# Compact column factors spread by TensorE, first loads of x held to six chunks ahead, and loads issued one by one beside the column groups

## The chip, the cores and the metric

One NeuronCore of a Trainium2 chip runs the whole program. The metric is the device time of one execution in microseconds, median of several runs; lower is better.

## The reference

The input x has 16 channels M on a 1024 x 1024 grid (rows T, columns S), all float32. Two layers of the same form follow each other, each with its own weights:

```python
wI  = w + eye(16)
ret = einsum('MTS,MN->NTS', x, wI)
hq  = einsum('MTS,TIM->ITS', x, qw1);  ret += einsum('ITS,TIM->MTS', hq, qw2)
hk  = einsum('MTS,SIM->ITS', x, kw1);  ret += einsum('ITS,SIM->MTS', hk, kw2)
ret += x * qdd[row t, channel] + x * kdd[column s, channel]
```

I has two values. So each layer multiplies the 16 channels of a point by a 16 x 16 matrix that is a sum of one that depends on its row t (qw1, qw2, qdd) and one that depends on its column s (w, kw1, kw2, kdd).

## The kernel before

A partition holds one channel of one eighth of the columns (8 eighths x 16 channels = 128 partitions), and a block is 128 rows, so X is one block of x: 128 rows x 128 columns in each partition. There are 8 blocks (BLOCKS), of 16 chunks (CHUNKS) of 8 rows each. Each chunk is one load of 512 KB. RT[:, l] holds the row matrices of layer l for one block, RS[:, l] the column matrices of layer l for all columns. For use in a matmul, a compact 16 x 16 matrix is spread with a mask into a block-diagonal weight matrix: GpSimd makes WA (row matrices of layer 0 for T1, column matrices of layer 1 for S2), and GpSimd and VectorE make WB in turn (odd and even groups; column matrices of layer 0 for S1, row matrices of layer 1 for T2), each in a ring of 4 slots.

Per block there are four products, all by TensorE:
- T1 (line 644), by chunks of rows: Y = X times row matrices of layer 0. ScalarE copies PSUM to Y (L412).
- S1 (L662), by 16 groups of columns: X times column matrices of layer 0. VectorE adds the result to Y (L542), which closes layer 0.
- S2 (L681), by 16 groups, two groups behind S1: Y times column matrices of layer 1. ScalarE copies PSUM back into X (L422).
- T2 (L694), 32 groups of 4 rows, 2 per chunk: Y times row matrices of layer 1. VectorE adds X and writes OUT (L555), which is stored.

TensorE's order is fixed: T1 of block 0; then for each block a **column phase** (S1 and S2 interleaved) and a **row phase**, in which two T2 groups are followed by one T1 chunk of the next block. TensorE's program is written out in full for all blocks. X and Y have room for 3 more chunks (SLACK), so that chunks 0 to 2 of the next block can be loaded before the row phase; a row phase loads chunk o + 3 after the T2 of its chunk o.

All DMAs are issued in order by SP. At the start of a column phase SP issues three x loads of the next block, then eight loads that copy the row matrices of layer 1 from DRAM to the eight groups of 16 partitions (load_rows, L252, 128 KB each, 8 KB to a partition), and, once all T1 matrices are made, eight more for layer 0 of the next block. In the row phase SP stores chunks, loads x, and after chunk 11 (PROD_STORE) stores the next block's row matrices, which VectorE has computed (product_op), to DRAM in pieces of 64 bytes.

Before the first block the column matrices RS are computed. For layer 0, the factor kw2 is loaded compactly to 8 partitions (KR0) and spread by TensorE: eight fills (L627, `sel` selects the partition, 512 columns each) write all eight PSUM banks. VectorE multiplies each bank by kw1 (L512) and adds it to RS (L522); `right_done` counts the sums. For layer 1, sixteen loads of 128 KB bring kw2 already repeated to all 128 partitions (load_right, L238) into the slack of Y and X, and VectorE computes from SBUF (columns_of_layer1, L530 to L535). SP issues all x loads of block 0 in this stage without any wait between chunks 4 and 15.

Of the kernel before, what the change touches and what calls it, by code (L numbers as in the profile page):

```python
# [4 lines left out]
P = 128  # L5
CH = 16
T, S = 1024, 1024
HALVES = 2
# [34 lines left out]
PROD_STORE = 11  # L43
PARAMS = 2 * RANK * CH + CH
# [8 lines left out]
def cross_conv_kernel(nc, x, first_rows, row_params, col_left, col_right0, col_right1, w, products, out):  # L53
# [13 lines left out]
    with ctx:  # L67
# [3 lines left out]
        def sem(name):  # L71
            return ctx.enter_context(nc.semaphore(name))
# [29 lines left out]
        KR1 = [buf[:, PAIRS:ALL, :, :].rearrange("q a b c -> q (a b c)")[:, 0:RANK * SIDE * CH]  # L102
               .rearrange("q (i s n) -> q i s n", i=RANK, s=SIDE) for buf in (Y, X)]
# [20 lines left out]
        rs1_done = sem("rs1_done")  # L124
# [100 lines left out]
        def _(sp):  # L225
# [22 lines left out]

            def load_rows(place, l, first_row, rows, signal):
                src = products[bass.ds(place, 1), :, first_row:first_row + rows].rearrange("b c t n -> (b c) (t n)")  # L250
                for p in range(EIGHTHS):
                    sp.dma_start(RT[CH * p:CH * (p + 1), l, first_row:first_row + rows].rearrange("q t n -> q (t n)"),  # L252
                                 src).then_inc(signal, DMA)
# [43 lines left out]
            store_products(BLOCKS * LAYERS, PF[:, 0], first_stored)  # L297
            load_x(0, 1)
# [27 lines left out]
        def _(pool):  # L326
# [58 lines left out]
            pool.wait_ge(mask_ready, 3)  # L385
            pool.wait_ge(rt_first, DMA * EIGHTHS)
# [7 lines left out]
            pool.wait_ge(rs1_done, len(KR1))  # L394
            for g in range(SLOTS):
                if g % 2:
                    s1_matrices(0, g)
                s2_matrices(0, g)
# [51 lines left out]
        def _(dve):  # L450
# [53 lines left out]
            def unit_place(u):  # L504
                part, i = u // RANK, u % RANK
                return FILLED[u][:, :].rearrange("q (s n) -> q s n", n=CH), slice(QUARTER * part, QUARTER * (part + 1)), i

            def unit_product(u):

                bank, part, i = unit_place(u)  # L510
                dve.wait_ge(right_full, u + 1)
                nc.vector.tensor_tensor(bank, bank, KL[:, 0, i, part].unsqueeze(2).broadcast_to([P, QUARTER, CH]),  # L512
                                        ALU.mult).then_inc(unit_step, 1)

            def unit_sum(u):
                bank, part, i = unit_place(u)
                dve.wait_ge(unit_step, u + 1)

                dve.wait_ge(base_ready, CH)
                dve.wait_ge(right_done, u)  # L520
                at = RS[:, 0, part, :]
                nc.vector.tensor_tensor(at, bank, at, ALU.add).then_inc(right_done, 1)  # L522

            def columns_of_layer1(h):

                shape = [P, SIDE, CH]
                part = slice(SIDE * h, SIDE * (h + 1))
                dve.wait_ge(right_loaded[1 + h], DMA * EIGHTHS)
                for i in range(RANK):
                    chained(nc.vector.tensor_tensor(KR1[h][:, i], KL[:, 1, i, part].unsqueeze(2).broadcast_to(shape),  # L530
                                                    KR1[h][:, i], ALU.mult))
                chained(nc.vector.tensor_tensor(KR1[h][:, 0], KR1[h][:, 0], KR1[h][:, 1], ALU.add))

                dve.wait_ge(base_ready, LAYERS * CH)
                nc.vector.tensor_tensor(RS[:, 1, part, :], KR1[h][:, 0], RS[:, 1, part, :], ALU.add  # L535
                                        ).then_inc(rs1_done, 1)
# [49 lines left out]

            masks()
# [26 lines left out]
        def _(pe):  # L614
# [36 lines left out]
            def s1(k, g):  # L651
                pe.wait_ge(wb_odd if g % 2 else wb_even, wb_made(s1_groups(k) + g) + 1)
                if not (k == 0 and g < RING):
                    pe.wait_ge(b_done, s1_done(k) + S1_ADDS * (g - RING + 1))
                elif g == 0:

                    pe.wait_ge(right_done, UNITS)
# [116 lines left out]
```

## Time and profile before

| | us |
|---|---|
| median of 3 runs | 821.16 |
| lowest and highest | 814.57, 825.33 |
| profiled execution, its time | 824.33 |
| profiled execution, its span | 822.5 |
| TensorE busy | 699.4 |
| mean granted TensorE clock | 0.938 |

The span is the time from the first to the last instruction on the engines in the profile; some 2 us of the execution lie around it. A busy time is the time in which an engine has at least one instruction running. The granted clock is a share of 2.4 GHz. A row of a view by stretches has: start and end, length, then for TensorE's matmuls, its weight loads, VectorE, ScalarE and GpSimd the busy time and in brackets the instructions, then the granted clock, the DMA engines' busy share and GB/s. A row of a timeline has start, length, engine, line, operation, count, and in brackets the engine's idle time before it with what ended it. A row of waits has total, times and longest.

### The profile page before, as it was taken

How to read it: one execution, taken by the hardware profiler on the slowest of the kernel's cores; microseconds unless marked ns; L12 is line 12 of the kernel's file. 1: busy time of each engine (PE TensorE's matmuls, PEld its weight loads, DVE VectorE, ACT ScalarE, POOL GpSimd, SP SyncE). 2: the span in 40 equal slices, each digit the busy share in tenths (PEclk: the TensorE clock that was granted, in tenths of full speed). 3: DMA queues.
4: the chain of work that ended last, by engine and by line, in shares of the span. 5: the costliest groups of instructions: out<-in, count | busy, mean ns of one | idle time of the engine just before them, and what ended most of it. 6: DMA issues, size and time to landing. Idle time of an engine off the chain costs nothing.

```text
span 822.5 us, 42184 instructions
## 1 busy us (share of the span) xinstructions
PE 699.4 (85%) x18448; PEld 650.2 (79%) x18448; DVE 534.2 (65%) x801; ACT 393.3 (48%) x673; POOL 519.9 (63%) x456
## 2 busy tenths in 40 slices
PE   7365999779898799978999589985999979998997
PEld 2355989778898788868888588885988869897987
DVE  5462967467675667646776467654866557666978
ACT  6242963249332683336733366332853349433930
POOL 2263877548575686756777467672876648776843
PEclk9676999989899999988999889998999979999999
DMA  7996049960779409892199903988048960789037
GB/s 168 219 319 97 4 139 350 285 174 4 259 258 318 113 4 333 291 271 51 56 353 273 261 7 102 335 261 248 5 157 322 292 175 4 268 311 234 5 129 282
DMA packets 78566, 159.08 MB, mean 193 GB/s; under 512 B 42048, under 2 KB 43072, under 8 KB 76224
## 3 DMA queue, kind: packets, MB, share of 16 engines
q1 hardware_dynamic: 78408, 156.59, 61.6%
q8 instruction: 146, 2.39, 1.2%
q14 instruction: 12, 0.10, 0.0%
HBM read 87.22 MB, written 69.34 MB: 190 GB/s over the span
## 4 chain that ended last, share of the span: by engine, by line
PE 47%; issue 16%; DMA 10%; POOL 8%; ACT 7%; SPq 6%; DVE 6%; ACTq 0%; DVEq 0%; POOLq 0%
PE PB L694 15%; PE PA L644 12%; PE PB L662 10%; PE PA L681 10%; DMA X<-in_x_dram 9%; ACT X L422 6%; POOL WA L204 4%; DVE OUT L555 3%; SPq L247 2%; POOL WB L212 2%; DVE WB L212 2%; POOL WB L204 1%; SPq L238 1%; SPq L252 1%; SPq L227 1%
## 5 line engine op out<-in xcount | busy, mean ns | idle before, releaser
L412 ACT ACTIVATE Y<-PA 128x512 f32<-128x512 f32 (+1 forms) x256 | 146.2, 630 | 291.4 <-PE PA L644 291.4
L422 ACT ACTIVATE X<-PA 64x512 f32 (+3 forms) x384 | 233.4, 608 | 99.4 <-PE PA L681 90.5
L694 PE MATMUL PB<-Y,WB 128*128 128x128 f32 x2048 | 266.9, 282 | 3.3 <-issue 3.2
L555 DVE TENSOR_TENSOR OUT<-PB,X 128x512 f32<-128x512 f32 x256 | 173.3, 685 | 144.4 <-PE PB L694 101.4
L694 PEld LDWEIGHTS PB<-Y,WB 128*128 128x128 f32 x2048 | 242.9, 189 | 14.0 <-issue 5.2
L542 DVE TENSOR_TENSOR Y<-PB,Y 128x512 f32 (+1 forms) x256 | 164.7, 687 | 118.5 <-PE PB L662 112.3
L212 POOL TENSOR_TENSOR WB<-RT,mask 128x512 f32<-128x512 f32 x128 | 160.6, 1255 | 99.8 <-PE PB L694 98.5
L644 PE MATMUL PA<-X,WA 64*64 64x64 f32 x8192 | 164.1, 231 | 57.6 <-issue 30.4
L644 PEld LDWEIGHTS PA<-X,WA 64*64 64x64 f32 x8192 | 145.2, 143 | 77.0 <-issue 35.2
L204 POOL TENSOR_TENSOR WA<-RS,mask 128x512 f32<-128x512 f32 x128 | 134.5, 1050 | 106.0 <-PE PA L681 72.7
L681 PE MATMUL PA<-Y,WA 64*64 64x128 f32 x4096 | 170.6, 283 | 31.0 <-issue 26.9
L662 PE MATMUL PB<-X,WB 64*64 64x128 f32 x4096 | 173.7, 291 | 21.1 <-issue 16.5
L204 POOL TENSOR_TENSOR WA<-RT,mask 128x512 f32<-128x512 f32 x128 | 145.7, 1140 | 57.3 <-PE PA L644 34.8
L681 PEld LDWEIGHTS PA<-Y,WA 64*64 64x64 f32 x4096 | 147.0, 138 | 37.9 <-issue 30.1
L662 PEld LDWEIGHTS PB<-X,WB 64*64 64x64 f32 x4096 | 152.4, 144 | 26.0 <-issue 25.6
L204 POOL TENSOR_TENSOR WB<-RS,mask 128x512 f32<-128x512 f32 x64 | 84.8, 1325 | 31.8 <-PE PB L662 20.5
L212 DVE TENSOR_TENSOR WB<-RT,mask 128x512 f32<-128x512 f32 x128 | 104.4, 815 | 0.0
L204 DVE TENSOR_TENSOR WB<-RS,mask 128x512 f32<-128x512 f32 x64 | 62.2, 974 | 0.0
L493 DVE TENSOR_TENSOR PROD<-QP 128x256 f32<-128x256 f32 x32 | 20.7, 652 | 11.2 <-DMA QP<-in_rows_dram 11.2
L429 ACT ACTIVATE RS<-RT,delta 128x128 f32<-128x128 f32 x32 | 12.5, 573 | 4.9 <-DVE RT L591 4.9
L627 PE MATMUL PA<-OUT,RT 8*128 8x512 f32 x8 | 7.2, 1072 | 5.8 <-DMA OUT<-in_right_dram 5.8
L497 DVE TENSOR_TENSOR PROD<-PROD 128x256 f32<-128x256 f32 x16 | 10.3, 646 | 0.1
(30 smaller groups left out, 48.5 us busy)
## 6 DMA issues: line engine op xcount, KB each, us to landing
X<-in_x_dram SPq DMA_DIRECT2D x128, 512.0 KB, 5.9
out_dram<-OUT SPq DMA_DIRECT2D x128, 512.0 KB, 4.4
RT<-products SPq DMA_DIRECT2D x120, 128.0 KB, 7.7
products<-PROD SPq DMA_DIRECT2D x16, 128.0 KB, 7.2
Y<-in_right_dram SPq DMA_DIRECT2D x8, 128.0 KB, 8.2
X<-in_right_dram SPq DMA_DIRECT2D x8, 128.0 KB, 11.5
RT<-products SPq DMA_DIRECT2D x8, 96.0 KB, 4.6
QP<-in_rows_dram SPq DMA_DIRECT2D x8, 80.0 KB, 3.9
```

The lines of the kernel that those rows point to most:

```text
L204: engine.tensor_tensor(dst.rearrange("q (t a n) -> q t a n", t=CHUNK, a=PARTS), r, m, ALU.mult).then_inc(ready, 1)
L212: engine.tensor_tensor(dst.rearrange("q (t p n) -> q t p n", t=FEW, p=EIGHTHS), r, m, ALU.mult).then_inc(ready, 1)
L247: sp.dma_start(products[bass.ds(place, 1)].rearrange("b c t n -> (b t) c n"), src).then_inc(signal, DMA)
L412: nc.scalar.activation(rows_of(Y, k, j)[:, :, WIDE * h:WIDE * (h + 1), :].rearrange("q a s c -> q a c s"), PA[HALVES * (j % RING) + h][:, ...
L422: nc.scalar.activation(columns_of(block_of(X, k), dst, WIDE * i + NARROW * g), by_columns(PA[HALVES * (g % RING) + i][src, :]), ACT.Copy). ...
L493: nc.vector.tensor_tensor(prod[:, n], q1.unsqueeze(2).broadcast_to(shape), q2.unsqueeze(1).broadcast_to(shape), ALU.mult).then_inc(prod_st ...
L542: nc.vector.tensor_tensor(at, by_columns(PB[HALVES * (g % RING) + h][:, :]), at, ALU.add).then_inc(b_done, 1)
L555: nc.vector.tensor_tensor(rows(OUT[:, o % OUT_SLOTS]), PB[g % SLOTS][:, :].rearrange("q (a c s) -> q a c s", a=FEW2, c=PAIR), rows(rows_of ...
L644: last = nc.tensor.matmul(PA[HALVES * (j % RING) + h][part(o), WIDE * r:WIDE * (r + 1)], matrix(WA[:, j % SLOTS], h, r), rows_of(X, k, j)[ ...
L662: last = nc.tensor.matmul(PB[HALVES * (g % RING) + h][part(o), ROWS * v:ROWS * (v + 1)] .rearrange("q (a c) -> q a c", c=PAIR), matrix(WB[ ...
L681: last = nc.tensor.matmul(PA[HALVES * (g % RING) + i][part(h ^ i), ROWS * v:ROWS * (v + 1)] .rearrange("q (a c) -> q a c", c=PAIR), matrix ...
L694: last = nc.tensor.matmul(PB[g % SLOTS][:, COLS * r:COLS * (r + 1)], WB[:, g % SLOTS, P * r:P * (r + 1)], rows_of(Y, k, t2_chunk(o))[:, (i ...
```

## The change

1. Layer 1's factor kw2 is loaded compactly, like layer 0's: two loads of 128 KB to 8 partitions (KR1), in place of sixteen. Eight more fills on TensorE spread it, each behind one of T1's chunks 3 to 10 of block 0, using the four PB banks in turn. VectorE does the same product and sum for them (units 8 to 15). columns_of_layer1 and `rs1_done` are gone; their waits are for `right_done` = 16.
2. TensorE starts with 12 matmuls on zeros (warm_up); GpSimd's first spread waits for them, since their operands lie in WA.
3. In the start-up, the loads of x chunks 6 to 15 each wait until T1 has done chunk j - 6.
4. In a column phase SP issues one part of layer 1's row matrices at each of groups 0 to 7, one part of layer 0's at each of groups 5 to 12, and an x chunk at groups 9, 11 and 13. Each such step waits until VectorE has added the groups before it.

```diff
+RT0_FROM = 5
+X_AT = (9, 11, 13)
+X_AHEAD = 6
+FILL_FROM = 3
+WARM = 12
...
-        KR1 = [buf[:, PAIRS:ALL, :, :].rearrange("q a b c -> q (a b c)")[:, 0:RANK * SIDE * CH]
-               .rearrange("q (i s n) -> q i s n", i=RANK, s=SIDE) for buf in (Y, X)]
+        KR1 = [buf[0:EIGHTHS, PAIRS:ALL, :, :].rearrange("q a b c -> q (a b c)")[:, 0:RANK * SIDE * CH]
+               for buf in (Y, X)]
...
+        def unit_bank(u):
+
+            return FILLED[u] if u < UNITS else PB[u % len(PB)]
...
-            def load_right(h):
-
-                for p in range(EIGHTHS):
-                    sp.dma_start(KR1[h][CH * p:CH * (p + 1)].rearrange("q i s n -> q (i s n)"),
-                                 col_right1[h, p:p + 1].broadcast_to([CH, RANK * SIDE * CH])
-                                 ).then_inc(right_loaded[1 + h], DMA)
...
             def s_phase(k, more):
-                if more:
-                    if not first(k):
-                        sp.wait_ge(b_done, s1_done(k))
-                    else:
-                        sp.wait_ge(rs1_done, len(KR1))
-                    for j in range(SLACK):
-                        load_x(k + 1, j)
+
                 sp.wait_ge(prod_stored, DMA * LAYERS * (k + 1))
                 if first(k):
-                    sp.wait_ge(right_done, UNITS)
-                    sp.wait_ge(rs1_done, len(KR1))
+
+                    sp.wait_ge(right_done, LAYERS * UNITS)
                 else:
 
                     for made in (wb_even, wb_odd):
                         sp.wait_ge(made, wb_made(t2_groups(k - 1) + T2_GROUPS))
-                load_rows(LAYERS * k + 1, 1, 0, ROWS, rt_loaded[1])
-                if more:
-
-                    sp.wait_ge(wa_ready, s2_groups(k))
-                    load_rows(LAYERS * k, 0, 0, ROWS, rt_loaded[0])
+
+                sp.wait_ge(wa_ready, s2_groups(k))
+                for g in range(GROUPS):
+                    rt1, rt0 = g < EIGHTHS, more and RT0_FROM <= g < RT0_FROM + EIGHTHS
+                    slack = more and g in X_AT
+                    if g and (rt1 or rt0 or slack):
+                        sp.wait_ge(b_done, s1_done(k) + S1_ADDS * g)
+                    elif not g and not first(k):
+                        sp.wait_ge(b_done, t2_done(k - 1) + T2_GROUPS)
+                    if rt1:
+                        load_part(LAYERS * k + 1, 1, g, 0, ROWS, rt_loaded[1])
+                    if rt0:
+                        load_part(LAYERS * k, 0, g - RT0_FROM, 0, ROWS, rt_loaded[0])
+                    if slack:
+                        load_x(k + 1, X_AT.index(g))
...
             store_products(BLOCKS * LAYERS, PF[:, 0], first_stored)
+            for h in range(len(KR1)):
+                sp.dma_start(KR1[h], col_right1[h]).then_inc(right_loaded[1 + h], DMA)
...
-            for h in range(len(KR1)):
-                load_right(h)
             load_q(0)
             for j in range(4, CHUNKS):
+                if j >= X_AHEAD:
+                    sp.wait_ge(a_full, j - X_AHEAD + 1)
                 load_x(0, j)
...
+            for u in range(UNITS, LAYERS * UNITS):
+                unit_product(u)
+                unit_sum(u)
             for n in range(LAYERS * PROD_OPS):
                 product_op(0, n // PROD_OPS, n % PROD_OPS)
-            for h in range(len(KR1)):
-                columns_of_layer1(h)
...
+            def warm_up():
+
+                pe.wait_ge(zeros_ready, 1)
+                for turn in range(WARM):
+                    last = nc.tensor.matmul(PB[RING * HALVES - 1][:, 0:P], WA[:, 0, 0:P], WA[:, 0, P:2 * P],
+                                            start=True, stop=True)
+                last.then_inc(warmed, 1)
+
             def fill(u):
 
-                nc.tensor.matmul(FILLED[u][:, :], sel[0:EIGHTHS], KR0[:, BANK * u:BANK * (u + 1)],
-                                 start=True, stop=True).then_inc(right_full, 1)
+                if u < UNITS:
+                    pe.wait_ge(right_loaded[0], DMA)
+                    values = KR0[:, BANK * u:BANK * (u + 1)]
+                else:
+                    h, at = (u - UNITS) // (UNITS // 2), BANK * ((u - UNITS) % (UNITS // 2))
+                    pe.wait_ge(right_loaded[1 + h], DMA)
+                    pe.wait_ge(right_done, u - len(PB) + 1)
+                    values = KR1[h][:, at:at + BANK]
+                nc.tensor.matmul(unit_bank(u)[:, :], sel[0:EIGHTHS], values, start=True, stop=True
+                                 ).then_inc(right_full, 1)
...
+            warm_up()
             pe.wait_ge(sel_ready, 1)
-            pe.wait_ge(right_loaded[0], DMA)
             for u in range(UNITS):
                 fill(u)
             for j in range(CHUNKS):
                 t1(0, j)
+                if 0 <= j - FILL_FROM < UNITS:
+                    fill(UNITS + j - FILL_FROM)
```

## Rows read from the trace of the kernel before

**Rows 1.** The page: span, DMA queue of instructions (packets, MB), chain of waits by engine.

```profile
span 822.5 us, 42184 instructions
...
q8 instruction: 146, 2.39, 1.2%
...
PE 47%; issue 16%; DMA 10%; POOL 8%; ACT 7%; SPq 6%; DVE 6%; ACTq 0%; DVEq 0%; POOLq 0%
```

**Rows 2.** Column phases as stretches: 0, 3, last, and the sum of 1 to 6.

```profile
74.60:109.80 35.20, 33.24 (x1038) 31.12 (x1030) 29.32 (x40) 27.75 (x46) 27.68 (x24) 0.95 0.02 5
...
358.50:401.30 42.80, 34.05 (x1025) 32.54 (x1017) 28.04 (x40) 27.82 (x46) 27.57 (x24) 0.89 0.42 97
...
752.50:787.10 34.60, 31.26 (x1023) 29.30 (x1013) 28.32 (x40) 27.75 (x46) 24.05 (x21) 1.00 0.22 47
...
sum 251.95, PE 205.09 PEld 196.06 DVE 167.23 ACT 166.88 POOL 163.21; mean PE 34.18 PEld 32.68 DVE 27.87 ACT 27.81 POOL 27.20
```

**Rows 3.** TensorE's waits in column phase 3, the longest.

```profile
PE PB L662 <- issue: 7.6, 2, 5.9
```

**Rows 4.** DMA queues in 262.25 to 276 us, then q8 in 276 to 302.4.

```profile
q1 hardware_dynamic: 1065, 4.11, 101.8%
q8 instruction: 2, 0.03, 1.0%
...
q8 instruction: 6, 0.10, 1.5%
```

**Rows 5.** Row phase 0 as a stretch, and TensorE's longest wait of row phase 1.

```profile
109.80:165.00 55.20, 50.98 (x1288) 47.71 (x1292) 34.47 (x56) 19.67 (x35) 36.75 (x32) 0.99 0.87 291
...
PE PA L644 <- issue: 2.7, 1, 2.7
```

**Rows 6.** Timeline of TensorE in the start-up: the first fills, then T1.

```profile
5.83 7.16 PE L627 MATMUL PA<-OUT,RT 8*128 8x512 f32 x8 [5.83 <-DMA OUT<-in_right_dram]
...
19.75 4.71 PE L644 MATMUL PA<-X,WA 64*64 64x64 f32 x192
...
32.07 1.76 PE L644 MATMUL PA<-X,WA 64*64 64x64 f32 x51 [6.83 <-issue]
38.99 1.99 PE L644 MATMUL PA<-X,WA 64*64 64x64 f32 x64 [5.16 <-DMA X<-in_x_dram]
...
47.50 3.62 PE L644 MATMUL PA<-X,WA 64*64 64x64 f32 x127 [2.56 <-issue]
...
63.65 3.06 PE L644 MATMUL PA<-X,WA 64*64 64x64 f32 x127 [3.52 <-issue]
73.10 1.86 PE L644 MATMUL PA<-X,WA 64*64 64x64 f32 x57 [6.39 <-issue]
```

**Rows 7.** Groups of instructions in 0 to 75 us: count, busy, mean ns, idle.

```profile
L644 PE MATMUL PA<-X,WA 64*64 64x64 f32 x1024 | 26.8, 280 | 28.4 <-issue 22.3 <-DMA X<-in_x_dram 5.4 <-POOL WA L204 0.7
...
L512 DVE TENSOR_TENSOR PB<-PB,RT 128x512 f32<-128x512 f32 x4 | 2.8, 699 | 1.7 <-PE PB L627 1.7
```

**Rows 8.** Two stretches of the start-up.

```profile
25.00:30.00 5.00, 0.25 (x13) 0.11 (x6) 1.66 (x2) 0.68 (x2) 1.10 (x1) 0.69 1.05 154
...
40.00:45.00 5.00, 4.73 (x177) 4.30 (x171) 4.89 (x5) 2.72 (x5) 3.15 (x3) 0.60 1.03 410
```

**Rows 9.** Timeline, end of column phase 0 and start of row phase 0.

```profile
98.08 1.29 DVE L542 TENSOR_TENSOR Y<-PB,Y 128x512 f32<-128x512 f32 x2
...
104.39 1.04 POOL L204 TENSOR_TENSOR WA<-RT,mask 128x512 f32<-128x512 f32 x1 [0.39 <-PE PA L681]
...
109.73 2.08 PE L694 MATMUL PB<-Y,WB 128*128 128x128 f32 x16
111.74 1.17 PE L644 MATMUL PA<-X,WA 64*64 64x64 f32 x64
```

**Rows 10.** DMA issues over the span: KB each, median us from issue to landing.

```profile
RT<-products SPq DMA_DIRECT2D x120, 128.0 KB, 7.7
...
RT<-products SPq DMA_DIRECT2D x8, 32.0 KB, 1.9
```

More of the change, by code:

```diff
@@ L123, in cross_conv_kernel @@
         right_done = sem("right_done")
-        rs1_done = sem("rs1_done")
+        zeros_ready = sem("zeros_ready")
+        warmed = sem("warmed")
         dve_step = sem("dve_step")
@@ L247, in store_products, with load_part @@
                 sp.dma_start(products[bass.ds(place, 1)].rearrange("b c t n -> (b t) c n"), src).then_inc(signal, DMA)
+            def load_part(place, l, p, first_row, rows, signal):
+                sp.dma_start(RT[CH * p:CH * (p + 1), l, first_row:first_row + rows].rearrange("q t n -> q (t n)"),
+                             products[bass.ds(place, 1), :, first_row:first_row + rows]
+                             .rearrange("b c t n -> (b c) (t n)")).then_inc(signal, DMA)
             def load_rows(place, l, first_row, rows, signal):
-                src = products[bass.ds(place, 1), :, first_row:first_row + rows].rearrange("b c t n -> (b c) (t n)")
                 for p in range(EIGHTHS):
-                    sp.dma_start(RT[CH * p:CH * (p + 1), l, first_row:first_row + rows].rearrange("q t n -> q (t n)"),
-                                 src).then_inc(signal, DMA)
+                    load_part(place, l, p, first_row, rows, signal)
             def s_phase(k, more):
-                if more:
-                    if not first(k):
-                        sp.wait_ge(b_done, s1_done(k))
-                    else:
-                        sp.wait_ge(rs1_done, len(KR1))
-                    for j in range(SLACK):
-                        load_x(k + 1, j)
                 sp.wait_ge(prod_stored, DMA * LAYERS * (k + 1))
                 if first(k):
-                    sp.wait_ge(right_done, UNITS)
-                    sp.wait_ge(rs1_done, len(KR1))
+                    sp.wait_ge(right_done, LAYERS * UNITS)
                 else:
@@ L385, in _ @@
             pool.wait_ge(mask_ready, 3)
+            pool.wait_ge(warmed, 1)
             pool.wait_ge(rt_first, DMA * EIGHTHS)
@@ L393, in _ @@
             pool.wait_ge(right_done, UNITS)
-            pool.wait_ge(rs1_done, len(KR1))
+            for g in range(1, SLOTS, 2):
+                s1_matrices(0, g)
+            pool.wait_ge(right_done, LAYERS * UNITS)
             for g in range(SLOTS):
-                if g % 2:
-                    s1_matrices(0, g)
                 s2_matrices(0, g)
@@ L504, in unit_place @@
             def unit_place(u):
-                part, i = u // RANK, u % RANK
-                return FILLED[u][:, :].rearrange("q (s n) -> q s n", n=CH), slice(QUARTER * part, QUARTER * (part + 1)), i
+                l, part, i = u // UNITS, u % UNITS // RANK, u % RANK
+                return unit_bank(u)[:, :].rearrange("q (s n) -> q s n", n=CH), l, slice(QUARTER * part, QUARTER * (part + 1)), i
             def unit_product(u):
-                bank, part, i = unit_place(u)
+                bank, l, part, i = unit_place(u)
                 dve.wait_ge(right_full, u + 1)
-                nc.vector.tensor_tensor(bank, bank, KL[:, 0, i, part].unsqueeze(2).broadcast_to([P, QUARTER, CH]),
+                nc.vector.tensor_tensor(bank, bank, KL[:, l, i, part].unsqueeze(2).broadcast_to([P, QUARTER, CH]),
                                         ALU.mult).then_inc(unit_step, 1)
             def unit_sum(u):
-                bank, part, i = unit_place(u)
+                bank, l, part, i = unit_place(u)
                 dve.wait_ge(unit_step, u + 1)
-                dve.wait_ge(base_ready, CH)
+                dve.wait_ge(base_ready, CH * (l + 1))
                 dve.wait_ge(right_done, u)
-                at = RS[:, 0, part, :]
+                at = RS[:, l, part, :]
                 nc.vector.tensor_tensor(at, bank, at, ALU.add).then_inc(right_done, 1)
[L524 to L536, printed above, removed]
             def add_columns(k, g):
@@ L585, in t_phase @@
                         product_op(k + 1, n // PROD_OPS, n % PROD_OPS)
+            nc.vector.memset(WA[:, 0, 0:2 * P], 0.0).then_inc(zeros_ready, 1)
             masks()
@@ L655, in s1 @@
                 elif g == 0:
-                    pe.wait_ge(right_done, UNITS)
+                    pe.wait_ge(right_done, LAYERS * UNITS)
                 for turn in range(NARROW):
@@ L751 @@
     left = _np.stack(left, axis=3)
-    right0 = right[0].reshape(EIGHTHS, QUARTERS, QUARTER, RANK, CH).transpose(0, 1, 3, 2, 4)
-    right1 = right[1].reshape(EIGHTHS, 2, SIDE, RANK, CH).transpose(1, 0, 3, 2, 4)
+    right0, right1 = (r.reshape(EIGHTHS, QUARTERS, QUARTER, RANK, CH).transpose(0, 1, 3, 2, 4) for r in right)
+    right1 = right1.reshape(EIGHTHS, 2, RANK * SIDE * CH).transpose(1, 0, 2)
     weights = _np.stack([par['w'][l].reshape(CH, CH) for l in range(LAYERS)], axis=1)
@@ L761 @@
               "in_right0_dram": right0.reshape(EIGHTHS, RANK * COLS * CH),
-              "in_right1_dram": right1.reshape(2, EIGHTHS, RANK * SIDE * CH),
+              "in_right1_dram": right1,
               "in_w_dram": weights.reshape(CH, LAYERS * CH)}
```

## Prediction

> **What bounds the kernel now.** I read the page first [rows 1]: TensorE leads the chain of waits with 47%, but "issue", idle time for which the chain names no other engine, holds 16% of it. So TensorE is the bound where it runs, and the question is where it stands still. The stretches answer it: eight column phases (s1 and s2, 16 groups each), eight row phases (t2 with the next block's t1), and a start-up of 74.6 us before the first column phase.
>
> Column phase 0 takes 35.20 us and the last 34.60, but the six between take 251.95 together, 42.0 each, with TensorE busy 34.2 in the mean [rows 2]. What differs is the DMA share: 0.02 in phase 0, 0.22 in the last, 0.42 in phase 3, one of the six. In phase 0 TensorE idles 2 us in all; in phase 3 "issue" alone makes 7.6 in two stalls, one of 5.9 [rows 3]. The DMA view of phase 2 shows what happens then [rows 4]. The instruction queue q8 brought 2 packets of 16 KB in the first 13.75 us, while q1, loaded to 101.8%, worked off the burst that SP issued at the phase's start (3 loads of x, 16 of RT); in the next 26.4 us it brought 6. I read the stalls as TensorE out of instructions: 256 of them fill one such packet, if the 2.39 MB that q8 moved are spread over the page's 42184 instructions, and two steps of a column phase (64 matmuls and 64 weight loads each) use just that many.
>
> A row phase keeps q1 at 0.87 of share and 291 GB/s and still takes 55.2 us, nearly all of it busy [rows 5]; no change is made there. Its own stalls of "issue" are 0 to 2.7 us (row phase 1 has the 2.7 [rows 5]), so a steady stream hurts little and a burst much.
>
> Start-up: T1 of block 0 runs from 19.75 to 74.55, 54.8 us, of which TensorE is busy 26.8 and idle 22.3 by "issue" and 5.4 by x [rows 6, 7]. The stretches show two kinds of saturation: 25 to 30 us has a full share but 154 GB/s (the right factors), 40 to 45 us 410 GB/s (x alone) [rows 8].
>
> **The change part by part.** The sum is against the profiled execution's own 824.33 us (span 822.5), 0.4% over the median of 821.16.
>
> *Column phases, the six middle ones.* The 16 RT loads and 3 of x no longer stand in a burst but are released one or two at a time by the add of a group. The same bytes then come over some 27 us instead of 13. Floor: the phases without a burst, 34.9 in the mean of phase 0 and the last, so 251.95 - 6 x 34.9 = 42.5 us at most. Against it stands what a trickle still costs TensorE. It was not shown here; nearest are the row phases, 0 to 2.7 us at twice the DMA share [rows 5], and I take 0.8 a phase: 4.8. **Gain 37.7**; bounds 42.5, and 21 if each phase still takes 38.5 (half of the excess stays).
>
> Does any load come too late? Phase 0 serves as the clock [rows 9]. The last RT part of layer 0 is released by 12 groups added (99.4), and POOL makes its first matrix from it at 104.39: 5.0 us. TensorE takes that matrix only at 111.74, another 6.3 us after it is made. Landing is 1.9 us (32 KB loads) to 7.7 (128 KB in a burst) [rows 10], plus half a microsecond of issue, so POOL waits 0 to 3.2 us under a cover of 6.3: nothing. Layer 1's last part is released by 7 groups and wanted by DVE after group 12, five groups or some 11 us on: nothing. The last x load goes out at 13 groups, some 17 us ahead of its T1. SP now waits inside the phase, but nothing else of SP's is due until the row phase's first store, and all its waits here are for groups that precede it.
>
> The Trainium skill ("DMA: Bandwidth & Descriptors", Bandwidth) asks for DMAs of 1 MiB and more and puts a fixed cost of some 2 us on each, which speaks against loads issued singly. Their number and size stay as they were here, and by its price (an estimate, 2.3 us for 128 KB) each lands inside the margins above; no run here shows it yet.
>
> *Last and first column phase.* The last has only the 8 loads of layer 1, and TensorE idles 3.3 of its 34.6 us [rows 2], most of it at group borders; 0.5 gained. Phase 0 receives the loads that used to lie before it; TensorE had begun it at the lower clock (0.95 over the phase), and after a denser T1 it should not. 0, bounds -1.5 and +1.5.
>
> *Start-up.* Removed: 16 loads of right factors, 2 MB at some 155 GB/s [rows 8], 13 us of all DMA engines; in their place two loads of 128 KB. Moved out: 3 x and 16 RT loads that lay over T1's last two stalls, 3.52 and 6.39 us [rows 6]. Removed from DVE: 8 operations of 1024 columns, replaced by 8 products and 8 sums of some 0.70 us each [rows 7], 11 us from about 27 on, hidden beside T1. Added to TensorE: 12 warm-up matmuls and 8 fills. A fill now is two records of 0.90 us for 512 columns (7.16 us for 8), against 0.13 for the 128 columns of t2 [rows 6, 9], 0.52 for 512: they ran at the lower level, 1.2 GHz, all 14 us of them, though the stretch's row says 1.00. The warm-up is 24 records of some 0.22 us, 5.3 us from about 1 on, so it ends 0.5 us past the landing of the right factor at 5.8. If the fills then run at the upper level they end at 14.6, and VectorE's last two sums of the banks T1 needs put its start at about 16 (an estimate); if not, at 20.3. As the old fills never raised the clock by themselves, I take it half: 17.5.
>
> T1 in itself: busy 26.8, at 1.17 a chunk [rows 9] 18.7; I take 23. Fills between chunks: 8 x 1.04 at the upper clock to 1.8 at the lower, 8.3 to 14, part of it in time that TensorE would have stood idle: 8.5. Idle: the stall that x alone made, 2.56 [rows 6], and one more like it stay, since loads six chunks ahead are still 3 MB; the 6.83 (right factors), 5.16 (x behind them), 3.52 and 6.39 go: 5. Sum 36.5, so phase 0 begins at 54 instead of 74.6: **gain 20.5**. Best case: 16 + 18.7 + 8.3 + 4 = 47; worst: 20.3 + 26.8 + 14 + 2 = 63, or gains of 27.5 and 11.5. The product stores (2 of 128 KB in 64-byte pieces) are issued after the last x and before phase 0's first RT part, whose matrix is wanted 26 us later: covered.
>
> *Sum.* 824.3 - 37.7 - 0.5 - 20.5 = 765.6 in the profile's terms; times 821.16/824.33, **763 us**.
>
> **Rivals.**
> A: the trickle hurts as much as half of the burst. For it: phases 0 and last had not only less in a burst but less altogether. Against: row phases bear 291 GB/s. Gain of 21 in place of 37.7: 779.
> B: T1 of the start-up stays slow. A fill between chunks occupies 8 rows of the array, the fills before did not lift the clock in 14 us, and the fetch of instructions lags while x runs at 410 GB/s. T1 then is bound by these: gain 11.5 or a little less, 773; with A 788.
> C: the stalls are not the DMA queue's doing. They would stay in the column phases, only the start-up gains: 824.3 - 20.5 = 803.8, so 801. Against: the uneven packets of q8 [rows 4]. The Trainium skill ("DMA: Bandwidth & Descriptors", Queues, rings and completion order) says that a DMA engine goes round its queues packet by packet. By that rule a code fetch waits for one packet of data at most, however long the queue, and spreading the loads gives nothing. Its view of the queues is what this rival takes; the two stalls under a full q1 speak against it.
> D, slower: a load released late lands late, at every column phase. DVE's add after group 12 waits for all 8 parts of layer 1, and behind it the adds that release SP's next loads; TensorE's s1 of two groups on waits for DVE. It decides from a landing of 11 us, against 7.7 in the burst; to outweigh the gains (58.7, and 16.4 for 2% more) it needs 75/7 = 10.7 us a phase beyond the margin, landings near 22 us. Time then 840. Against it: the burst has its 19 loads queued at once, a trickle two.
>
> **How the numbers follow.** Forecast, both gains near their size: 0.62. A or B alone: 0.22. A and B: 0.06. C: 0.06. D or another loss beyond 2%: 0.02, a loss or gain within 2% 0.02. The range runs from 746 (both best cases, and 3 us from phase 0 and row phases) to 787 (nearly A and B). 2%, 16.4 us, is about what a measurement of this kernel can tell from none, as its three runs lie 1.3% apart. Under 804.7 lie the forecast, A, B and most of C: 0.93 faster; 0.05 within; 0.02 slower.
>
> **What would show it.** Right: middle column phases of 35 to 36 us with granted clock near 1.00, issue stalls under 1.5 us each, and DMA share even over the first three quarters; q8 packets about every 4 us. First s1 matmul at 50 to 58 us, no x wait above 2 us in T1, fills under 0.6 us a record at least at the beginning. Row phases unchanged, the wait for the last x chunk (1 to 4.5 us) and the product stores ahead of it still there. Wrong: issue stalls in column phases beside single loads (A, C), fill records at 0.9 us and T1 at 1.9 us a chunk (B), DVE waiting for RT behind group 12 (D).

## The result, and the profile after

The changed kernel takes **792.62 us** (median of 10 runs, 788.91 to 800.46) against 823.36 for the kernel before in 10 runs: ratio 0.9635, 95% interval 0.9595 to 0.9676. It is faster, but by 30.7 us where 58.7 were forecast, and 792.6 lies above the range of 746 to 787. The times below are medians of all runs of a kernel, while the ratios leave out runs of a slower state, more than 1.5% above the fastest of the same kernel: among them five of the ten of the kernel with the burst put back, and one of 1325.55 us of the changed kernel's repeat.

The profiled execution has a span of 792.9 us, 29.6 less than before. Its column phases 0, 1, 3 and last as stretches, and the sum of phases 1 to 6 (same columns as [rows 2]):

```profile
64.46:103.15 38.69, 33.04 (x1039) 30.86 (x1029) 30.38 (x42) 27.94 (x47) 28.25 (x26) 0.96 0.47 107
157.45:197.50 40.05, 32.78 (x1039) 30.93 (x1029) 26.18 (x40) 27.66 (x46) 25.91 (x24) 0.96 0.40 107
344.74:383.95 39.21, 31.50 (x1037) 29.22 (x1028) 29.29 (x40) 27.61 (x46) 25.68 (x25) 1.00 0.41 114
719.61:757.38 37.77, 31.83 (x1036) 29.39 (x1028) 25.85 (x40) 27.59 (x46) 22.51 (x22) 1.00 0.16 52
...
sum 230.55, PE 192.23 PEld 179.35 DVE 167.28 ACT 166.07 POOL 160.60; mean PE 32.04 PEld 29.89 DVE 27.88 ACT 27.68 POOL 26.77
```

Against [rows 2], the six middle phases fell from 251.95 to 230.55 us, and phase 0 and the last rose, from 35.20 to 38.69 and from 34.60 to 37.77. Of the 21.4 us that the six gained, 12.9 are busy time of TensorE (205.09 before, 192.23 now) and only 8.5 are idle time (46.9 before, 38.3 now). The instructions are the same; what changed is the granted clock, 0.88 to 0.93 in the six phases before and 0.96 to 1.00 now. So the phases with long stalls paid twice, once in idle time and once in the lower clock that the trace shows in them. Laid out by stage, the 29.6 us are:

| stage | before | after | gain | forecast |
|---|---|---|---|---|
| start-up, to the first column phase | 74.6 | 64.5 | 10.1 | 20.5 |
| column phases 1 to 6 | 251.95 | 230.55 | 21.4 | 37.7 |
| column phase 0 | 35.2 | 38.7 | -3.5 | 0 |
| last column phase | 34.6 | 37.8 | -3.2 | 0.5 |
| row phases 0 to 6 | 390.8 | 385.9 | 4.9 | 0 |
| last row phase | 35.4 | 35.5 | -0.1 | 0 |

TensorE's timeline in the start-up, which answers to [rows 6]:

```profile
6.45 4.09 PE L645 MATMUL PA<-OUT,RT 8*128 8x512 f32 x8
10.34 7.03 PE L645 MATMUL PB<-OUT,RT 8*128 8x512 f32 x8
17.30 5.17 PE L662 MATMUL PA<-X,WA 64*64 64x64 f32 x181
25.81 2.39 PE L662 MATMUL PA<-X,WA 64*64 64x64 f32 x75 [3.34 <-issue]
28.13 2.07 PE L645 MATMUL PB<-Y,RT 8*128 8x512 f32 x2
30.13 1.99 PE L662 MATMUL PA<-X,WA 64*64 64x64 f32 x64
32.04 2.07 PE L645 MATMUL PB<-Y,RT 8*128 8x512 f32 x2
34.04 1.99 PE L662 MATMUL PA<-X,WA 64*64 64x64 f32 x64
...
57.52 4.52 PE L662 MATMUL PA<-X,WA 64*64 64x64 f32 x192
```

The warm-up works on the first four fills (4.09 us for 8 records) and is spent after them (7.03 for the next 8, as before). From 28 us on, T1's chunks and the new fills alternate with no gap between them, at 3.9 us a pair: 1.99 a chunk, where row phases need 1.17 [rows 9], and 2.07 a fill. The stretch says the same:

```profile
28.10:57.60 29.50, 29.50 (x469) 16.61 (x471) 9.73 (x14) 9.06 (x16) 8.31 (x8) 0.50 0.45 146
57.60:64.40 6.80, 6.38 (x316) 6.27 (x320) 6.63 (x9) 4.05 (x8) 4.71 (x5) 0.76 0.02 6
```

TensorE is busy 29.50 of 29.50 us at a granted clock of 0.50, the lower level. Behind the last fill, T1's chunks stand alone: the granted clock is 0.50 up to 60 us and 1.00 from 61 on, 0.76 over this stretch. The stalls that the change aimed at are gone, and a full TensorE at half its clock stands in their place.

The waits of TensorE over the whole span, of the changed kernel (name, total, times, longest):

```profile
PE PB L680 <- issue: 20.0, 21, 2.1
PE PA L662 <- issue: 16.0, 13, 3.3
PE PA L699 <- issue: 14.7, 21, 2.2
PE PA L662 <- DMA X<-in_x_dram: 13.1, 11, 3.4
```

The long stalls of column phases ([rows 3]: 5.9 us) are no more; 42 short ones of S1 and S2 (L680 and L699), the longest 2.2 us, make 34.7 us together. And the DMA queues in column phase 2, 251.77 to 264 us, then 264 to 290:

```profile
q1 hardware_dynamic: 401, 1.59, 42.7%
q8 instruction: 3, 0.05, 1.7%
...
q8 instruction: 6, 0.10, 1.9%
```

Instruction packets now come every 4.1 us in the first part and every 4.3 in the second, where [rows 4] has one in 6.9 and then one in 4.4. So the delay of packets beside the burst is gone. These intervals don't say how fast packets could come, since a phase needs the same number however long it lasts: 9 in the 38.28 us of this phase, and 9 in the 34.15 us of the same phase of the kernel with small loads (below).

### The profile page after: what moved, and what is told of

It reads as the page before. It is cut to its first block, busy times and chain, and to the rows that moved or that the text cites. A ratio compares the mean times of both kernels' runs of the same rounds, so it can differ in the third digit from the quotient of the medians.

```text
span 792.9 us, 42340 instructions
## 1 busy us (share of the span) xinstructions
PE 706.1 (89%) x18488; PEld 642.2 (81%) x18488; DVE 529.9 (67%) x810; ACT 392.9 (50%) x673; POOL 509.4 (64%) x456
## 3 DMA queue, kind: packets, MB, share of 16 engines
q8 instruction: 146, 2.39, 1.3%
## 4 chain that ended last, share of the span: by engine, by line
PE 53%; issue 15%; POOL 11%; DVE 7%; DMA 7%; SPq 3%; ACT 3%; DVEq 0%; POOLq 0%; ACTq 0%
PE PB L712 17%; PE PA L662 14%; PE PB L680 9%; PE PA L699 9%; POOL WA L210 6%; DMA X<-in_x_dram 6%; POOL WB L218 3%; PE PB L645 3%; DVE OUT L555 3%; ACT X L436 2%; SPq L250 2%; POOL WB L210 2%; DVE WB L218 2%; DVE Y L542 2%; DMA RT<-products 1%
## 5 line engine op out<-in xcount | busy, mean ns | idle before, releaser
L218 POOL TENSOR_TENSOR WB<-RT,mask 128x512 f32<-128x512 f32 x128 | 156.5, 1223 | 104.7 <-PE PB L712 98.2
L662 PE MATMUL PA<-X,WA 64*64 64x64 f32 x8192 | 166.3, 231 | 29.6 <-issue 16.0
L210 POOL TENSOR_TENSOR WA<-RT,mask 128x512 f32<-128x512 f32 x128 | 141.2, 1107 | 72.3 <-PE PA L662 37.1
L680 PE MATMUL PB<-X,WB 64*64 64x128 f32 x4096 | 161.0, 276 | 28.9 <-issue 20.0
L699 PE MATMUL PA<-Y,WA 64*64 64x128 f32 x4096 | 160.3, 273 | 21.0 <-issue 14.7
L680 PEld LDWEIGHTS PB<-X,WB 64*64 64x64 f32 x4096 | 136.3, 134 | 38.4 <-issue 38.4
L699 PEld LDWEIGHTS PA<-Y,WA 64*64 64x64 f32 x4096 | 136.7, 132 | 27.6 <-issue 19.0
L210 POOL TENSOR_TENSOR WB<-RS,mask 128x512 f32<-128x512 f32 x64 | 81.1, 1268 | 31.5 <-PE PB L680 18.8
L218 DVE TENSOR_TENSOR WB<-RT,mask 128x512 f32<-128x512 f32 x128 | 100.4, 784 | 0.0
L210 DVE TENSOR_TENSOR WB<-RS,mask 128x512 f32<-128x512 f32 x64 | 58.9, 922 | 0.0
L526 DVE TENSOR_TENSOR PB<-PB,RT 128x512 f32<-128x512 f32 x12 | 8.4, 697 | 25.2 <-PE PB L645 25.2
L507 DVE TENSOR_TENSOR PROD<-QP 128x256 f32<-128x256 f32 x32 | 21.4, 675 | 0.0
```

Source lines behind the costliest of these rows:

```text
L210: engine.tensor_tensor(dst.rearrange("q (t a n) -> q t a n", t=CHUNK, a=PARTS), r, m, ALU.mult).then_inc(ready, 1)
L218: engine.tensor_tensor(dst.rearrange("q (t p n) -> q t p n", t=FEW, p=EIGHTHS), r, m, ALU.mult).then_inc(ready, 1)
L507: nc.vector.tensor_tensor(prod[:, n], q1.unsqueeze(2).broadcast_to(shape), q2.unsqueeze(1).broadcast_to(shape), ALU.mult).then_inc(prod_st ...
L662: last = nc.tensor.matmul(PA[HALVES * (j % RING) + h][part(o), WIDE * r:WIDE * (r + 1)], matrix(WA[:, j % SLOTS], h, r), rows_of(X, k, j)[ ...
L680: last = nc.tensor.matmul(PB[HALVES * (g % RING) + h][part(o), ROWS * v:ROWS * (v + 1)] .rearrange("q (a c) -> q a c", c=PAIR), matrix(WB[ ...
L699: last = nc.tensor.matmul(PA[HALVES * (g % RING) + i][part(h ^ i), ROWS * v:ROWS * (v + 1)] .rearrange("q (a c) -> q a c", c=PAIR), matrix ...
```

## Experiments

Each ratio is against the kernel before on the same chip. "Changed kernel" means the one predicted.

**The two parts alone.** The burst put back into the changed kernel:

```diff
-                for g in range(GROUPS): ... load_part / load_x beside group g
+                for j in range(SLACK):
+                    load_x(k + 1, j)
+                ...
+                load_rows(LAYERS * k + 1, 1, 0, ROWS, rt_loaded[1])
+                load_rows(LAYERS * k, 0, 0, ROWS, rt_loaded[0])
```

> The changed kernel with the burst of loads at each column phase's start put back; only the start-up is changed. If the two parts of the change add up as the two traces suggest, the first column phase starts at 64 to 65 us as in the changed kernel, the six middle column phases take 252 us together again, and phase 0, which now gets the burst that used to lie over T1, takes 40 to 42 us in place of 35: 0 to 6 us faster than before. Rival: the start-up gain of the changed kernel came from the loads moved out of it by the column part as well, so the start-up alone is worth 10 us or more.

Measured: 830.92 us, ratio 1.0073 (0.9988 to 1.0157): no gain at all. The first column phase starts at 65.3, 9.3 us earlier, the six middle ones take 252.3 together as expected, and column phase 0, which now has the burst to itself, takes 45.30 in place of 35.20:

```profile
65.33:110.63 45.30, 33.51 (x1041) 30.91 (x1030) 30.52 (x42) 27.98 (x48) 27.88 (x26) 0.96 0.47 92
```

This kernel does not keep the burst where the kernel before had it. SP issues the product stores only at 66.35 us, after a wait of 13.5 us for VectorE's products, which stand behind the new products and sums, and the burst follows them. From SP's timeline here, then in the kernel before:

```profile
69.12 1.38 SPq L237 DMA_DIRECT2D X<-in_x_dram  x3
71.16 8.74 SPq L253 DMA_DIRECT2D RT<-products  x16
...
54.79 2.41 SPq L227 DMA_DIRECT2D X<-in_x_dram  x3
57.47 8.39 SPq L252 DMA_DIRECT2D RT<-products  x16
```

So the burst left the start-up here too, and this run can't tell what the start-up edits gain with the burst still over T1.

The column part in the kernel before (its start-up with all sixteen loads and without warm-up, fills or limit):

> The kernel before with only the column phases' loads released group by group. If the parts add up: the six middle column phases take 230 us together, phase 0 38 to 39, the last 37 to 38; the start-up loses the loads that lay over T1's last chunks (stalls of 3.5 and 6.4 us) and ends at 65 to 68 in place of 74.6, although nothing in it is changed. Time 20 to 27 us faster than before. Rival: the start-up still ends at 74, and the gain is only 16.

Measured: 788.25 us, ratio 0.9591 (0.9468 to 0.9714): not to be told from the whole change, and more than the 20 to 27 us expected. Its first column phase starts at 64.7, as in the changed kernel, with phase 0 at 37.33 and the six at 223.5. So the loads moved out of the start-up give its 10 us without the start-up edits, and with them there is no more. What the edits take away and what they add cancel: from T1's start at about 19 us to the first column phase, TensorE here is busy 25.9 us and idle 19.8, and in the changed kernel, from 17.3 us, busy 43.4 and idle 3.8.

**What holds the clock down.** Fills of the changed kernel that contract over 128 rows, the added ones zero. GpSimd clears the two buffers, and their loads follow x chunk 3:

```diff
-                nc.tensor.matmul(unit_bank(u)[:, :], sel[0:EIGHTHS], values, ...
+                    values, pick = KR1[h][:, at:at + BANK], sel     # 128 partitions
+                nc.tensor.matmul(unit_bank(u)[:, :], pick, values, ...
...
+            for h in range(len(KR1)):
+                nc.gpsimd.memset(KR1[h], 0.0).then_inc(cleared, 1)
```

> The changed kernel with one thing different: the eight fills between T1's chunks contract over all 128 rows (119 and more of them zeros in both operands) instead of 8. Theory F, that the 8-row fills held TensorE's clock at its lower level: T1 chunks take 1.2 us and fills 1.0 instead of 1.9 and 2.0, the granted clock from 28 to 57 us is mostly 1.00, and the first column phase starts at 50 to 55 us in place of 64.5: 10 to 14 us faster than the changed kernel. Rival G, that the pace of 3.9 us a chunk comes from the lockstep with VectorE and ScalarE or from the code fetch: no change, start at 64 to 65.

Measured: 781.50 us, ratio 0.9485 (0.9372 to 0.9598). The first column phase starts at 54.65 us, 9.8 earlier than in the changed kernel. TensorE's timeline of this kernel:

```profile
25.30 1.48 PE L666 MATMUL PA<-X,WA 64*64 64x64 f32 x75 [2.83 <-issue]
26.71 2.07 PE L649 MATMUL PB<-Y,RT 128*128 128x512 f32 x2
28.72 1.52 PE L666 MATMUL PA<-X,WA 64*64 64x64 f32 x50
31.42 0.46 PE L666 MATMUL PA<-X,WA 64*64 64x64 f32 x14 [1.18 <-issue]
31.81 1.13 PE L649 MATMUL PB<-Y,RT 128*128 128x512 f32 x2
32.87 1.17 PE L666 MATMUL PA<-X,WA 64*64 64x64 f32 x64
33.97 1.12 PE L649 MATMUL PB<-Y,RT 128*128 128x512 f32 x2
```

From the second of these fills on (31.81 us), fills and chunks take 1.12 and 1.17 us, and the stretch from 27.5 us to the first column phase has a granted clock of 0.94:

```profile
27.50:54.60 27.10, 22.96 (x780) 15.46 (x782) 18.27 (x24) 12.74 (x23) 14.50 (x14) 0.94 0.57 198
```

Theory F stands: nothing but the rows of the fills was changed in TensorE's work, and the pace went from 3.9 to 2.15 us a pair. Rival G falls. One thing the rows of the fills can't explain: the 75 matmuls at 25.30, ahead of any of these fills, went at the upper level too (1.48 us, against 2.39 for the same 75 in the changed kernel), and the first fill and the chunk behind it at the lower again. What made this difference was not tried. But it doesn't carry the result: in the eight profiles with 8-row fills between the chunks, TensorE's granted clock was 0.50 from 35 to 55 us in each, and in the three with 128-row fills it was 1.00 from 35 to 45.

The changed kernel without the warm-up:

```diff
-            warm_up()
-            pool.wait_ge(warmed, 1)
```

> The changed kernel without the twelve warm-up matmuls. If they do what the first four fills of the changed kernel suggest (0.43 us a record against 0.85 to 0.88), all eight first fills take 1.7 us again, T1 starts at 19 to 20 us in place of 17.3, and the first column phase at 66 to 67: 2 us, less than can be told in the time. Rival: T1's start hangs on VectorE's sums or on the first matrix, and T1 starts at 17 to 18 without the warm-up too.

Measured: 796.40 us, ratio 0.9625 (0.9509 to 0.9741). All 16 records of the first fills are slow and T1 starts at 19.08 in place of 17.30; the first column phase starts at 66.5. The warm-up is worth 1.8 to 2 us, below what the times can tell.

```profile
5.16 7.16 PE L642 MATMUL PA<-OUT,RT 8*128 8x512 f32 x8 [5.16 <-DMA OUT<-in_right_dram]
12.12 7.03 PE L642 MATMUL PB<-OUT,RT 8*128 8x512 f32 x8
19.08 3.16 PE L659 MATMUL PA<-X,WA 64*64 64x64 f32 x108
```

And without the six-chunk limit:

```diff
-                if j >= X_AHEAD:
-                    sp.wait_ge(a_full, j - X_AHEAD + 1)
```

> The changed kernel without the six-chunk limit on the first loads of x. If T1 of the start-up is bound by TensorE at its lower clock with fills between (3.9 us a chunk), x is there in any case and the limit is worth nothing: first column phase at 64 to 66 us, time within 0.5% of the changed kernel. Rival: the limit keeps the instruction fetch free; without it T1 has stalls of 2 to 3 us every two chunks again and the column phase starts at 70 or later, 6 us or more slower than the changed kernel.

Measured: 795.90 us, ratio 0.9672 (0.9575 to 0.9769); first column phase at 66.5 us against 64.5. At the pace that the fills set, the limit is worth 2 us at most in the stage, and nothing that the times can tell.

**What the column phases still pay for.** The changed kernel with the x loads of column phases shrunk, which leaves out most of x in chunks 0 to 2 of block 2 and all later ones:

```diff
+                            sp.dma_start(rows_of(X, k + 1, j)...[:, 0:CH], x[...][:, 0:CH])   # k >= 1
```

> The changed kernel, but from block 2 on the three x loads in a column phase bring only 16 of 4096 bytes x4 per partition (x of these chunks is left out, the rest is as it was). Theory X, that each 512 KB load holds the instruction fetch up by 1 to 1.7 us while the 128 KB ones cost next to nothing: column phases 1 to 5 take 34.5 to 35.5 us in place of 37.5 to 40, 13 to 20 us less in all. Rival R, that the RT parts or the group-by-group waits cost as well: not under 36.5 us a phase, 5 to 8 us less in all.

Measured: 784.31 us, ratio 0.9537 (0.9433 to 0.9641); phases 1 to 6 take 218.7 together, 36.4 each. That is between the two expectations and nearer the second.

```profile
sum 218.66, PE 193.45 PEld 181.64 DVE 167.68 ACT 166.39 POOL 162.16; mean PE 32.24 PEld 30.27 DVE 27.95 ACT 27.73 POOL 27.03
```

Then with the RT loads shrunk too, which leaves out most of the row matrices as well:

```diff
+                    few = ROWS if first(k) else 2
+                        load_part(LAYERS * k + 1, 1, g, 0, few, rt_loaded[1])
```

> The changed kernel, but from block 1 on every load of a column phase is shrunk: RT parts to 2 of 128 rows, x loads to 16 elements a partition (the rest of these is left out); number, place and waits of the loads as before. Theory L, that the data of single loads holds up the instruction fetch: column phases 1 to 6 fall to 34.5 to 35.5 us each, 207 to 213 together, and the last to 34.5 to 35.5. Rival W, that the waits of SP and the order of the loads cost, not their bytes: 218 to 230 together as in the changed kernel and with small x loads, and the last at 36 to 38.

Measured: 776.29 us, ratio 0.9369 (0.9272 to 0.9466). Phases 1 to 6 as the first and the last of the six, and their sum:

```profile
162.26:196.04 33.78, 32.46 (x1034) 30.91 (x1029) 28.07 (x40) 27.98 (x47) 27.91 (x24) 0.96 0.05 11
...
615.80:649.68 33.88, 32.57 (x1038) 30.75 (x1028) 28.11 (x40) 27.73 (x46) 27.51 (x24) 0.95 0.08 24
sum 202.73, PE 190.70 PEld 180.63 DVE 170.24 ACT 166.61 POOL 165.46; mean PE 31.78 PEld 30.10 DVE 28.37 ACT 27.77 POOL 27.58
```

TensorE's waits by "issue" in S1 and S2 over its span:

```profile
PE PB L687 <- issue: 8.9, 11, 2.1
...
PE PA L706 <- issue: 2.2, 7, 0.8
```

11.1 us are left of 34.7, most of them in phase 0, whose loads are whole. In phase 3 alone, the changed kernel and then this one:

```profile
PE PB L680 <- issue: 5.5, 6, 1.3
...
PE PB L687 <- issue: 0.4, 2, 0.2
```

And the queues in phase 2, the changed kernel (38.28 us) and then this one (34.15 us):

```profile
q1 hardware_dynamic: 1129, 4.34, 41.7%
q8 instruction: 9, 0.15, 1.8%
...
q1 hardware_dynamic: 1088, 0.58, 5.6%
q8 instruction: 9, 0.15, 1.8%
```

With the same number of loads at the same places behind the same waits, but hardly any bytes, a phase takes 33.8 us: SP's waits cost nothing, and the data of the loads cost 4.6 us a phase (38.4 less 33.8; 3.4 by the repeat of the changed kernel, below). The RT loads cost more of it (36.4 less 33.8, 2.7) than the x loads (2.0, and nothing clear of the scatter). What goes with the bytes is "issue" time of TensorE; its waits for VectorE and GpSimd in the six phases stay (11.8 us in the changed kernel, 9.8 here). So rival W falls, and of Theory L the first half is shown: the data is what costs. That it costs by holding up the instruction fetch is the reading that fits "issue" and the late packets of [rows 4], but no run here changed the fetch by itself.

The last phase (36.2) did not fall below 35.5 as expected, nor did any kernel with this instruction stream bring it under 34.4; a stall of 1.7 us at its first group recurs in the profiles of the changed kernel, the one with small x loads and the one with full rows. What makes it was not tried.

Do the cut or the shape of the loads matter? The x loads as four of 32 partitions each, one at each of groups 4 to 15:

```diff
-                        load_x(k + 1, X_AT.index(g))
+                        load_x_quarter(k + 1, g - X_FROM)      # X_FROM = 4
```

> The changed kernel with the three x loads of a column phase cut into four loads of 128 KB each (32 partitions), one at each of groups 4 to 15. Theory X, that one load of 512 KB holds the fetch up for longer than its share: column phases 1 to 6 fall to 36 to 37 us each, 6 to 12 us less in all. Rival B, that the bytes count and not how they are cut: the stalls are smaller but more, 225 to 232 us together as in the changed kernel.

Measured: 802.85 us, ratio 0.9727 (0.9661 to 0.9792), phases 1 to 6 232.5 together: no gain, rather a loss, so Theory X falls. The RT loads cut by rows over all 128 partitions (in the kernel of the next paragraph):

```diff
-                        load_part(LAYERS * k + 1, 1, g, 0, ROWS, rt_loaded[1])
+                        load_slice(LAYERS * k + 1, 1, g, rt_loaded[1])     # 16 rows, 128 partitions
```

> The kernel with full-row fills and late product stores, and each RT load of a column phase cut the other way: 16 rows of the block for all 128 partitions (1 KB each) in place of all 128 rows for 16 partitions (8 KB each). Bytes, number and moments are the same. The 8 KB pieces ran at some 160 GB/s, the 4 KB ones of x at 410. Theory P, that the fetch waits for as long as the DMA engines are busy, and the narrow loads keep them busy the longest: column phases 1 to 6 fall from 228 to 208 to 218 us together, the time from 773 to 757 to 767. Rival B, that only the bytes count: 224 to 232 together and no change of the time.

Measured: 775.40 us, ratio 0.9388 (0.9309 to 0.9467), phases 1 to 6 230.7 together against 228.3: no change. But this does not decide against Theory P, because the edit hardly shortened what P blames: by the DMA shares of the six phases, the engines were busy about 96 us of them here and about 104 without the edit (both are estimates, share times length). Nor do the quartered x loads decide it: they raised that time from about 93 to 118 us, and the phases took 232.5 us where two profiles of the changed kernel took 230.6 and 223.3. In both kernels the bytes stayed, and so did the cost within the scatter; the small loads took away bytes and busy time of the DMA engines together. Which of the two TensorE pays for is open.

**A version that beats both.** Full-row fills, and the product stores one chunk later, behind the last x load:

```diff
-PROD_STORE = 11
+PROD_STORE = 12
```

> The kernel with full-row fills, and the product stores of the row phase issued behind the last load of x (after chunk 12 in place of 11). The last T1 chunk of each row phase no longer waits for x, which cost 1 to 4.5 us a block: row phases 0 to 6 take 365 to 378 us together in place of 390, so 765 to 772 us; in return the stores of chunks 13 to 15 and the first RT part go out up to 5 us later. Rival: the last chunk's wait turns into one of the first RT parts or of OUT slots, and the time stays at that of the full-row fills, 778 to 784.

Measured: **773.01 us**, ratio 0.9386 (0.9320 to 0.9452), 1 us above the range expected. Row phases 0 to 6 take 373.2 us together, 16.6 less than with full rows alone (389.8), and TensorE's wait for x is nearly gone:

```profile
PE PA L666 <- DMA X<-in_x_dram: 1.8, 5, 0.8
```

It was 13.1 in the changed kernel and 15.0 with full rows alone. Column phases 1 to 6 took 228.3 in this profile, within the scatter.

**Scatter.** The changed kernel once more:

> The changed kernel once more, unaltered, for the scatter of its stages from one profiled execution to the next and beside the two others on one chip. First column phase at 64 to 66 us, T1 at 17.3; column phases 1 to 6 between 221 and 233 us together, phase 0 38 to 42. If the stages scatter by less than 3 us, the differences of 12 us and more between other kernels' sums stand; if by 10, only those of 16 and more do.

Measured: 799.66 us, ratio 0.9673 (0.9558 to 0.9787). First column phase at 65.3 us, T1 at 17.34, phases 1 to 6 223.3 us together:

```profile
sum 223.25, PE 190.28 PEld 178.51 DVE 166.17 ACT 166.31 POOL 161.78; mean PE 31.71 PEld 29.75 DVE 27.70 ACT 27.72 POOL 26.96
```

So the start-up repeats within 1 us, while this sum scatters by 7 (223 to 231 in the two profiles of the same kernel). The 20 us and more of small loads stand; the 5 to 12 us of the x loads alone are a direction, not a size; and differences between 221 and 232 mean nothing. Against the kernel before, the three kernels measured beside each other here (this one, the one without the warm-up and the one with RT loads by rows) count as unclear, although each interval lies below 1; nothing above rests on those three comparisons.

## Why the prediction was wrong

The sign was right and the size was not: half of the forecast gain came.

**Start-up, T1 in itself (36.5 us forecast, 47.2 measured).** The start of T1 was right (17.5 forecast, 17.3 measured), and the half effect of the warm-up too. The term that failed is "busy 23 and fills 8.5": they took 28.2 and 16.6 us of busy time (which overlap by some 1.4). It mixed the two clocks, while one of them held: the prediction itself noted that 14 us of 8-row fills had left TensorE at the lower level, and still put such fills between the chunks at near the upper level's price. Rival B named this and priced T1 too low: its worst case has 26.8 and 14 with 2 idle, 42.8 us in all. The granted clock over T1 was 0.54, and the full-row fills show the rows of the fills as the cause. The idle term (5) was nearly right: 3.8.

**Start-up, where its gain comes from.** The prediction credited the right factors' loads and the moved loads together. The start-up edits with the burst kept move the first column phase forward by 9.3 us and pay 10.1 back in phase 0, and they do so with the burst moved behind its start; the column part alone brings the same 10 us with the old start-up. So the moved loads alone account for the gain. They had been priced in the start-up and set to 0 in phase 0. That 0 (bounds of 1.5) is a step that failed: phase 0 took 3.5 us more, and in other profiles of this start-up up to 6.

**Column phases, cost of a trickle (0.8 us a phase forecast, about 3.5 measured against 34.9, 4.6 against 33.8).** I took the row phases as the nearest row: twice the load and small stalls. The row was not near enough. A row phase asks for fewer instructions: a chunk in 3.1 us has 80 matmuls, a step of the column phase has 64 in 1.8. That this is why it bears its loads better is an argument, as no run varied it. What the runs show is that the bytes of the single loads cost the difference. Rival A ("half of the burst's harm stays") is what happened: 38.4 us a phase against its 38.5 (37.2 in the repeat). A and B together were priced at 788 and given 6%; they came true together, with the phases at the ends on top, at 792.6. The range stopped short of the case "A and B" and so held only one of two shortfalls that have separate causes. One working of this part does not come out of the figures that it names: 2.39 MB over the page's 42184 instructions would be 57 bytes each and 289 to a packet of 16 KB, not 256. Over TensorE's own 36896 matmuls and weight loads it is 65 bytes and 253 to a packet, so the count holds only if nearly all the packets are TensorE's.

**The rest.** Rival C is out: without the loads' data the stalls went from 34.7 to 11.1 us. The Trainium skill's rule on which it rests ("DMA: Bandwidth & Descriptors", Queues, rings and completion order: an engine goes round its queues packet by packet) would leave the fetch a delay of a packet of data each time. By that rule the fetch's delay would not grow with what is queued. The trace speaks against this: an instruction packet came every 6.9 us beside the saturated q1 of [rows 4], every 4.1 to 4.3 beside single loads. What a packet waited for, it does not show. Rival D is out too: RT loads land in 3.2 us in the median, against 7.7 in [rows 10], and GpSimd's two waits for them (12.63 and 4.03 us) both lie in the start-up. From the DMA issues and the waits of the changed kernel:

```profile
RT<-products SPq DMA_DIRECT2D x120, 128.0 KB, 3.2
```

```profile
POOL WA L210 <- DMA RT<-products: 16.7, 2, 12.6
```

The prediction's estimate of 2.3 us for such a load comes from a fixed cost of some 2 us in the Trainium skill ("DMA: Bandwidth & Descriptors", Anatomy of one DMA — SWDGE (gpsimd) path), which the page fits to loads issued from GpSimd. The trace has 3.2 us for loads issued by SP, 0.9 more. Row phases stayed as forecast: the 4.9 us less in the table are within their scatter, as the repeat has 389.5. Open is by what way the data of the loads hold TensorE up: no experiment here changed the instruction fetch itself.

## What to carry to other kernels

An engine's idle time that names no other engine is worth reading stage by stage, beside the DMA share: here it grew with the data that was loaded beside an engine whose program is written out in full. A run with the same loads and hardly any bytes tells whether the data or the waits cost; spreading a burst took away half of such a bill, and taking the bytes away took the rest. Before small-contraction matmuls are put between large ones, look at what clock the trace shows while they run alone; zero rows cost no time and kept it up here. And loads moved from one stage to another have a price in the new one: run each half of a change alone before crediting it.

## What the runs showed of the hardware that was not expected

Matmuls over 8 rows of 512 float32 columns between T1 chunks went with a granted clock of 0.50 though TensorE was busy 100% of the stretch; the same with 128 rows, mostly zeros, ran at the upper level from the second fill on (2.07, then 1.13 us). Long stalls of the column phases went with a granted clock of 0.88 to 0.93, short ones with 0.96 to 1.00, which made 12.9 us of busy time over six phases. RT loads of 8 KB and of 1 KB pieces, and x loads of 512 and of 128 KB, cost the column phases the same within the scatter. Product stores in 64-byte pieces, two of 128 KB, hold SP's queue for 5.8 us, and everything issued behind them waits; moving them behind one more x load was worth 16.6 us in the row phases.
